# Unit 1's third convolution moved partly to 64-row tiles, and its gate work reordered

## The diff under test

- `pairs` gets a place for unit 1, filled by eight more copies: four issued by SyncE (for banks 0 and 2), four by GpSimd (for banks 1 and 3), once all of unit 1's inputs are cast.
- Unit 1's third convolution does its first three taps on 32-row tiles and the other six on 64-row tiles, first for banks 0 and 1, then for banks 2 and 3.
- Unit 0's third convolution, on 64-row tiles before and after, does all nine taps for banks 0 and 1 and then all nine for banks 2 and 3; before, each tap went to all four banks, and banks 0 and 2 were the first of a tap.
- VectorE applies all four gates of a unit, then adds x for r = 2 and 3; before, each addition stood behind its own gate.
- Unit 1's spatial convolution stands behind the fourth tap of unit 0's second convolution instead of the fifth, its gate spreading behind the seventh instead of the eighth.

```diff
-        pairs = sb("pairs", [P, 2, 2, PIX], F16)
+        pairs = sb("pairs", [P, UNITS, 2, 2, PIX], F16)
...
         def complete(kind, u, i):
-            return Q * stage(kind, u) + ((0, 2, 1, 3)[i] if (kind, u) == (2, 0) else i) + 1
+            return Q * stage(kind, u) + i + 1
...
-                        sp.dma_start(pairs[quad(2 * pair + term), i, :, :], qa[quad(2 * pair + i), 0:2, :]).then_inc(pairs_in, 16)
+                        sp.dma_start(pairs[quad(2 * pair + term), 0, i, :, :], qa[quad(2 * i + pair), 0:2, :]).then_inc(pairs_in, 16)
+
+            sp.wait_ge(q_pool, 2)
+            sp.wait_ge(q_act, 2)
+            sp.wait_ge(q_dve, 4)
+            for i in range(2):
+                for term in range(2):
+                    sp.dma_start(pairs[quad(term), 1, i, :, :], qa[quad(2 * i), 2:4, :]).then_inc(pairs_sp, 16)
...
             second_input(1, 0)
+            pool.wait_ge(q_pool, 2)
+            pool.wait_ge(q_act, 2)
+            pool.wait_ge(q_dve, 4)
+            for i in range(2):
+                for term in range(2):
+                    pool.dma_start(pairs[quad(2 + term), 1, i, :, :], qa[quad(2 * i + 1), 2:4, :]).then_inc(pairs_pool, 16)
...
                     apply_gate(u, r)
                     if (u, r) == (0, 2):
                         chan_gate(1)
+                for r in range(Q):
                     if not y_by_pool(r):
                         add_x(u, r)
...
-            def pair_product(tap, col, pair, i, start, stop):
+            def pair_product(u, tap, col, pair, i, start, stop):
...
-                src = pairs[both, i, s, :].rearrange("p (y x) -> p y x", x=W)
+                src = pairs[both, u, i, s, :].rearrange("p (y x) -> p y x", x=W)
...
-                dst = bank(2, 0, 2 * pair + i)[quad(col), :].rearrange("p (y x) -> p y x", x=W)[:, top:low, left:right]
+                dst = bank(2, u, 2 * i + pair)[quad(col), :].rearrange("p (y x) -> p y x", x=W)[:, top:low, left:right]
...
+            def pair_taps(u, taps, i):
+
+                if u == 0 and i == 0:
+                    pe.wait_ge(pairs_in, 16 * 2 * Q)
+                if u == 1 and i == 0:
+                    pe.wait_ge(pairs_sp, 16 * Q)
+                    pe.wait_ge(pairs_pool, 16 * Q)
+                for n in taps:
+                    for col in range(Q):
+                        for pair in range(2):
+                            mm = pair_product(u, BY_COLUMN[n], col, pair, i, n == 0, n == TAPS - 1)
+                            if n == TAPS - 1 and col == Q - 1:
+                                mm.then_inc(conv_mm, 1)
...
-                if n == 4:
+                if n == 3:
                     spatial_conv(1)
-                if n == 7:
+                if n == 6:
                     for r in range(Q):
                         spread_gates(1, r)
             pe.wait_ge(*emptied(1, 0, 0))
             keep_warm(5, early)
             for n in range(TAPS):
                 tap_products(1, 1, n)
-            for n in range(TAPS):
-                tap_products(2, 0, n)
-
-            for n in range(TAPS - 4):
-                tap_products(2, 1, n)
-            for rows in ((0, 1), (2, 3)):
-                for n in range(TAPS - 4, TAPS):
-                    tap_products(2, 1, n, rows)
+            third_ready(0)
+            for i in range(2):
+                pair_taps(0, range(TAPS), i)
+
+            for n in range(3):
+                tap_products(2, 1, n)
+            for i in range(2):
+                pair_taps(1, range(3, TAPS), i)
```

More of the change, by code:

```diff
@@ L183, in build @@
         inv_ok, inv_mm, w1_ok, w2_ok, w2_int_ok = sem("inv_ok"), sem("inv_mm"), sem("w1_ok"), sem("w2_ok"), sem("w2_int_ok")
-        band_ok, pairs_in = sem("band_ok"), sem("pairs_in")
+        band_ok = sem("band_ok")
+        pairs_in, pairs_sp, pairs_pool = sem("pairs_in"), sem("pairs_sp"), sem("pairs_pool")
         q_pool, q_act, q_dve, ratio_ok, total_ok, res_ok = sem("q_pool"), sem("q_act"), sem("q_dve"), sem("ratio_ok"), sem("total_ok"), sem("res_ok")
@@ L811, in pair_product, with third_ready @@
                 both = slice(2 * C * pair, 2 * C * (pair + 1))
-                src = pairs[both, i, s, :].rearrange("p (y x) -> p y x", x=W)
+                src = pairs[both, u, i, s, :].rearrange("p (y x) -> p y x", x=W)
                 rows = ROWS * h + a - 1
-                dst = bank(2, 0, 2 * pair + i)[quad(col), :].rearrange("p (y x) -> p y x", x=W)[:, top:low, left:right]
+                dst = bank(2, u, 2 * i + pair)[quad(col), :].rearrange("p (y x) -> p y x", x=W)[:, top:low, left:right]
                 return nc.tensor.matmul(dst, w2_pair[both, C * (3 * a + b):C * (3 * a + b + 1)],
                                         src[:, rows + top:rows + low, left + b - 1:right + b - 1], start=start, stop=stop)
+            def pair_taps(u, taps, i):
[10 more added lines that the diff above has]
+                                mm.then_inc(conv_mm, 1)
+            def third_ready(u):
+                pe.wait_ge(w2_ok, Q)
+                pe.wait_ge(q_pool, u + 1)
+                pe.wait_ge(q_act, u + 1)
+                pe.wait_ge(q_dve, 2 * (u + 1))
+                for i in range(Q):
+                    pe.wait_ge(*emptied(*EMPTIED_FIRST[2, u], i))
             def tap_products(kind, u, n, rows=range(Q)):
@@ L833, in tap_products @@
                 if n == 0 and kind == 2:
[L834 to L840, removed]
+                    third_ready(u)
+                elif n == 0 and (kind, u) in EMPTIED_FIRST:
                     for i in range(Q):
                         pe.wait_ge(*emptied(*EMPTIED_FIRST[kind, u], i))
[L843 to L850, removed]
                 terms = 2 if kind == 2 else 1
```

## The program it belongs to

```python
out = conv3x3(x, w_of_this_image)
out = out * channel_gate(mean over pixels)
out = out * spatial_gate(conv7x7 of mean and max over channels)
x = out + x
out = pact(bn(conv3x3(x, wquant(w1))), a1)      # "second convolution"
out = pact(bn(conv3x3(out, wquant(w2))), a2)    # "third convolution"
y = requant(out, s3) + requant(x, s3)
return pact(y, a3)
```

## Where the time went without the edit

| what | value |
|---|---|
| time, median of 3 (lowest, highest) | 100.98 us (100.93, 101.29) |
| the profiled execution's own time | 101.39 us |
| its span | 98.6 us |
| TensorE busy (PE) | 82.3 us, 83% |
| VectorE busy (DVE) | 57.3 us, 58% |
| ScalarE busy (ACT) | 38.7 us, 39% |
| GpSimd busy (POOL) | 27.9 us, 28% |
| moved by DMA | 9.35 MB |
| share of TensorE in the chain that ended last | 77% |

### Profiler output for the unedited kernel

The page is one execution under the profiler, slowest core; times in us unless marked ns, Lnnn a source line. Parts: engine busy times, 40 slices in busy tenths (PEclk is TensorE's granted clock), DMA queues, the critical chain, the costliest instruction groups (busy, mean ns, idle before and its releaser), DMA issues.

```text
span 98.6 us, 3990 instructions
## 1 busy us (share of the span) xinstructions
PE 82.3 (83%) x1777; PEld 46.9 (48%) x1777; DVE 57.3 (58%) x145; ACT 38.7 (39%) x92; POOL 27.9 (28%) x54
## 2 busy tenths in 40 slices
PE   5999999899989999999789999959999797465000
PEld 1344339367725453757345564714687456342000
DVE  2166564889253979129997703599100809969910
ACT  3345210794055800177781016257000805482800
POOL 1062300100000383002737000299600200683650
PEclk9999999999999999999999999999999999999655
DMA  1998221433033322330000000000296000275292
GB/s 54 360 414 353 97 97 42 153 113 101 12 113 110 106 60 58 108 106 0 0 7 0 7 0 7 0 0 0 60 216 163 7 0 7 63 205 165 61 267 101
DMA packets 4544, 9.35 MB, mean 95 GB/s; under 512 B 912, under 2 KB 1680, under 8 KB 4528
## 3 DMA queue, kind: packets, MB, share of 16 engines
q1 hardware_dynamic: 3696, 7.87, 24.5%
q0 software_dynamic: 448, 0.92, 3.5%
q10 hardware_dynamic: 384, 0.33, 1.2%
HBM read 5.96 MB, written 2.10 MB: 82 GB/s over the span
## 4 chain that ended last, share of the span: by engine, by line
PE 77%; ACT 7%; issue 6%; DVE 4%; POOL 3%
PE conv_ps L777 20%; PE conv_ps L925 13%; PE conv_ps L789 10%; PE trio_ps L789 8%; PE trio_ps L890 4%; PE conv_ps L815 4%; PE trio_ps L801 4%; PE misc_ps L903 3%; POOL out L366 3%; PE trio_ps L756 3%; PE misc_ps L801 2%; ACT levels L447 2%; PE trio_ps L919 2%; DVE conv L609 1%; ACT conv L399 1%
## 5 line engine op out<-in xcount | busy, mean ns | idle before, releaser
L777 PE MATMUL conv_ps<-xa,mixed 32*32 32x496 f32 (+3 forms) x576 | 19.6, 581 | 0.4 <-ACT mixed L395 0.4
L925 PE MATMUL conv_ps<-idle 128*128 128x512 f16 x60 | 17.3, 433 | 2.2 <-DVE idle L513 1.2
L777 PEld LDWEIGHTS conv_ps<-xa,mixed 32*32 32x32 f32 x576 | 10.0, 104 | 6.7 <-issue 3.2
L925 PEld LDWEIGHTS conv_ps<-idle 128*128 128x128 f16 x60 | 6.0, 109 | 10.1 <-issue 3.5
L622 DVE TENSOR_REDUCE stats<-trio_ps 128x16 f32<-128x512 f32 x16 | 9.9, 684 | 1.3 <-PE trio_ps L890 1.3
L341 POOL TENSOR_TENSOR y<-conv,xb 128x512 f32<-128x512 f32 x4 | 5.5, 1386 | 18.3 <-DVE conv L636 18.3
L789 PE MATMUL conv_ps<-y,w_int 32*32 32x496 f32 (+3 forms) x288 | 10.1, 581 | 0.3 <-issue 0.3
L366 POOL DMA_DIRECT2D out<-conv x14 | 7.4, 535 | 9.4 <-ACT conv L452 9.4
L789 PE MATMUL trio_ps<-y,w_int 32*32 32x496 f32 (+3 forms) x216 | 9.6, 580 | 0.0
L789 PE MATMUL misc_ps<-y,w_int 32*32 32x496 f32 (+3 forms) x72 | 9.5, 580 | 0.0
L801 PE MATMUL misc_ps<-qa,w_mat 32*32 32x496 f16 (+3 forms) x72 | 5.0, 373 | 3.2 <-issue 3.2
(11 more groups left out here) (126 smaller groups left out, 123.1 us busy)
## 6 DMA issues: line engine op xcount, KB each, us to landing
xa<-in_x SPq DMA_DIRECT2D x4, 512.0 KB, 5.4
xb<-in_x SPq DMA_DIRECT2D x8, 256.0 KB, 3.1
pairs<-qa SPq DMA_DIRECT2D x8, 128.0 KB, 2.6
out<-conv SPq DMA_DIRECT2D x16, 64.0 KB, 2.3
out<-conv POOLq DMA_DIRECT2D x14, 64.0 KB, 2.4
ex<-in_experts SPq DMA_DIRECT2D x1, 576.0 KB, 7.5
band<-in_band_rows SPq DMA_DIRECT2D x1, 384.0 KB, 2.9
w_raw<-in_w_rows SPq DMA_DIRECT2D x2, 144.0 KB
```

Source lines behind the costliest of these rows:

```text
L777: return nc.tensor.matmul(dst, mixed[quad(row), u, a, b, s::2], src[:, rows + top:rows + low, left + b - 1:right + b - 1], start=start, st ...
L925: nc.tensor.matmul(ps, idle[:, 0:P], idle[:, :], start=True, stop=True)
```

## A guess before measuring

After 81.3 us TensorE's third convolution of unit 1, then VectorE, were taken as the limit: 86.0 + 6.15 + 4.65 = 96.8 us of span instead of 98.6, and 0.3 us from the gates; predicted 98.9 us, range 97.6 to 100.2.

## Timing with the edit

The edit cost 1.3% of the run time.

The changed kernel takes 102.34 us (median of 4, 101.55 to 102.41) where the kernel before takes 100.96 (100.80 to 101.29) on the same chip: the ratio is 1.0126, 95% interval 1.0077 to 1.0176. It is slower by about 1.4 us, against a forecast of 98.9. Some executions of one and the same kernel take 1.5 to 3% longer than its others, mostly with a lower mean granted clock, and the ratios with an interval in this document leave those out.

What follows compares the result with a forecast made beforehand.

Steps and rivals of the forecast that it cites:

- VectorE's 6.15 us for unit 1 and the 4.65 us behind it stay: End of the kernel: VectorE's 6.15 us from first reading unit 1 to its last result, and 4.65 us after, stay unchanged.
- The last copy lands near 84.7: Unit 1's pair copies: four on each of two queues, last issued near 81.7, landing near 84.7 with contention.
- Six taps cost 2.7 us, 1.3 for banks 0 and 1: Unit 1's third convolution: groups of eight on 64-row tiles at 0.22 us, so six taps 2.7 us, half for banks 0 and 1.
- Banks 0 and 1 are complete at 86.0: Unit 1's third convolution: 84.7 + 1.3 gives banks 0 and 1 complete at 86.0 instead of 87.8.
- One of the standstills falls into the wait: Unit 1's third convolution: one of TensorE's two standstills, 1.99 and 1.24 us, probably falls into its wait for the copies.
- Unit 0 in halves frees VectorE 2 us sooner: Unit 0's third convolution: halves finish in turn, so VectorE begins some 2 us sooner and is free by about 85.
- The gates one tap sooner give 0.3 us: Unit 1's gates: earlier pair copies for unit 0 and part of a 0.57 us standstill, counted as 0.3 us.
- The strongest way to a slower kernel: the copies collide with instructions and stores, and land after 88.5: Unit 1's copies: a megabyte collides with instruction fetching and unit 0's stores, last pair after 88.5, time 101.8 us; slower 0.07.

## Looking back

### Why the prediction was wrong

The main cause of the measured loss is the eight added copies. They fill the DMA engines (share 0.8 to 1.07) from 80 to 86 us, the last lands at 86.61, and TensorE, which is done with its other taps at 83.1, waits 3.7 us with nothing to do; meanwhile its granted clock falls from 1.00 to 0.50, and the first half of the six taps takes 2.75 us instead of 1.33. VectorE can read unit 1 at 89.56 instead of 87.80, and everything behind keeps its length within 0.15 us. With the copies left out and the taps fed from unit 0's data, the kernel took 97.94 us (97.38 to 98.29), where the changed one took 101.53 (99.99 to 101.71) on the same chip.

Step by step:

- *VectorE's 6.15 us for unit 1 and the 4.65 us behind it stay.* Nearly right: 6.16 and 4.78.
- *The last copy lands near 84.7.* This step failed first, by 1.9 us. It took the pace of issuing (0.65 us a copy on one queue) for the limit and had two queues halve it. They did issue in half the time, the last at 81.34, but it landed 5.3 us later instead of 2.6, for the DMA engines were the limit: one queue already had them at a share of 0.9 in the kernel before. There eight copies took 7.3 us from the first issue to the last landing. In the changed kernel, from two queues, eight took 7.8 us, and 6.8 with the stores of unit 0 held until they had landed; the forecast had 5.6. What the stores cost the copies is not shown, as the same interval was 6.8 to 8.7 us in four more traces with these copies and unheld stores. The Trainium skill, in "DMA: Bandwidth & Descriptors", section "Where 436 GB/s comes from", has transfers within SBUF bound by the fabric at 435 GB/s. Between the first landing and the last the copies moved 186 GB/s in the kernel before, and 222 from two queues without stores, both at shares around 0.9; the measurement decides. Whether a copy within SBUF meets that bound twice, once to read and once to write, no run here shows.
- *Six taps cost 2.7 us, 1.3 for banks 0 and 1.* Nearly right at the full clock (376 ns a matmul, as in unit 0, and 1.47 us for the half), but the clock was left out of the sum: a fall of it was put at nothing, without a reason. At 0.50 a matmul takes 627 ns. With 16 warm-up matmuls in the wait and nothing else changed, the clock stayed at 1.00, and from the start of the six taps to VectorE's reading 1.5 us went by instead of 2.8. The times agree less clearly: 100.56 us with the warm-up, 101.53 without it on the same chip, but one of the four runs without it took 99.99. The Trainium skill, in "TensorE: Matmul & The Clock Gate", section "HAM oscillation — how this bites in real kernels", describes this: a wait for a DMA between groups of matmuls lets the clock drop, and the next group starts cold. The trace agrees. Even a wait of the predicted length, 82.6 to 84.7, is no safe case: the kernel before kept 1.00 through a standstill of 1.99 us, but with the stores held back TensorE waited 2.1 us, and the clock fell 2 us after it had gone on, a further short standstill of 0.55 us between.
- *Banks 0 and 1 are complete at 86.0.* They were at 89.5: 1.9 us from the landing, 1.4 from the slower matmuls (1.3 of it the clock), 0.2 from small delays. The forecast span was 96.5, with 0.3 us for the gates taken off; with these 3.5 us and the 0.3 us of the gates it is 100.3, and 100.5 was measured. In time part of the error was hidden, and by luck: the time outside the span was 1.8 us instead of the 2.8 of the kernel before, which nobody forecast and no profile explains.
- *One of the standstills falls into the wait.* Right, and the other is gone. By all signs TensorE's instructions come in blocks of 128 matmuls with their loads: the first stop was due after matmul 123, and the packet with the next block had been fetched at 84.4 to 85.4, before the taps began at 86.75. What the forecast named only as a danger is that the copies delay the block too. When the taps did not wait for the copies, TensorE stood still 2.82 us at matmul 123; without the copies, 1.17 us. So copies that land at 84.7 would not have been enough for 86.0: with the stores held they landed at 85.49, and TensorE stood still at matmul 123 until 87.11.
- *Unit 0 in halves frees VectorE 2 us sooner.* Right (79.58 instead of 81.44), and worth nothing, as VectorE then idled 4.39 us.
- *The gates one tap sooner give 0.3 us.* They gave nothing. VectorE's last addition of x ended at 65.84 instead of 67.09, and the copies for unit 0 started 1.1 us sooner, but their issuing took 7.03 us instead of 5.23, so unit 0's third convolution began at 77.4 as before. Two of the eight issues took 1.5 and 1.6 us instead of 0.6; two issues of 1.2 us or more were seen in every kernel with the new order of copies, and why was not tried.
- *The strongest way to a slower kernel: the copies collide with instructions and stores, and land after 88.5.* The right mechanism with the wrong threshold: with the fallen clock, 86.6 was enough. The collision with instructions is shown, the one with the stores is not.

The wait was also wider than it had to be, which neither the forecast nor a run took up: banks 0 and 1 need four of the eight copies, these had landed by 83.76, and TensorE waited for all eight until 86.61.

What stays open is the size of the loss. The ratio was 1.013 when the change was first timed; timed again, it took 101.53 us against 101.29, three of its runs at 101.5 to 101.7 and one at 99.99, under every run of the kernel before. By its mean granted clock (0.966, against 0.952 in the profiled run) that one probably kept its clock through the wait, so the loss may hang on whether the clock falls; no trace shows it. The moved gates and unit 0's order alone, with unit 1 as before, were no loss (101.19 us against 102.09 on their chip), but the source of that gain is not in the trace.

### What to carry to other kernels

A form that saves matmuls but needs a copy is only worth what the copy leaves of it: price the copy by the share and rate of the DMA engines in the windows of the trace, not by the pace of issuing. Where the share is already 0.9, a second queue adds little: here a megabyte took 6.8 us at best from two queues and 7.3 from one. Let the consumer wait for the part that it reads first, and not for all of it. If TensorE has to wait some 2 us or more, price the matmuls behind the wait at the lower level, or put warm-up matmuls into the wait, no more of them than it lasts: 16 of them ran 1.05 and 1.8 us past the landing. Before taking away a data wait, look for unexplained standstills at regular counts of matmuls: with many small tiles the delivery of instructions can be next in line, and DMA traffic lengthens it.

### What the runs showed of the hardware

- TensorE stopped at the same instruction in every form that ran without a longer wait there: after 123 matmuls of the last stage, and where the stage was long enough after 128 more. In the kernel before, the second block came 4.0 us after the first (85.23 and 89.23), about 31 ns a matmul, while sixteen 32-row tiles at a time used it up in 2.8 us.
- The arrival of a block depends on other DMA traffic: 3.7 us after the start of the stage without copies, 5.3 with a megabyte of copies on their way. The packet of 16 KB that brings it started 1.1 to 1.6 us into the stage in three traces without the copies and 2.3 to 3.1 in six with them.
- Eight copies of 128 KB from SBUF to SBUF took 7.3 us from the first issue to the last landing from one queue, and 6.8 from two with no store beside them. In single microseconds one queue moved 201 to 209 GB/s at shares of 0.86 to 0.91, two queues 209 to 275 at 0.93 to 1.03.
- Standstills of TensorE of 1.99 us in the kernel before, 1.74 with unit 1 as before, and 1.17 with neither wait nor copies left the granted clock at 1.00. It fell to 0.50 2.0 us into the wait of 3.7 us in the changed kernel, and 2.3 us into the one of 2.82 us without the data wait. With the stores held back, a wait of 2.1 us and another of 0.55 us 1 us later were followed by 0.50 while matmuls were running again.
